# Two transformer layers on one core: which of two score streams has the fifth PSUM bank

## The chip, the core and the metric

The kernel runs on one core of a Trainium2 chip. The metric is the device time of one execution in microseconds, as the median of several runs. On this core TensorE does the matrix products, VectorE and ScalarE read their results from PSUM, GpSimd does arithmetic in SBUF, and SyncE issues most of the transfers. The kernel uses eight PSUM banks of 128 x 512 fp32 values, and one score tile fills a bank.

## What is computed

The reference is a stack of eight layers on a tensor of 8 x 512 x 256, each added to its input after a layer norm: a multi-head attention with a decay matrix, a routed layer, a multi-head attention with rotary embedding, a routed layer, a single-head causal attention, a routed layer with capacity, a multi-head attention with latent keys and values and rotary embedding, and a routed layer with capacity. The change concerns the rotary and the latent layer, with 16 heads of 16 dimensions:

```
scores = einsum('bqhd,bkhd->bhqk', q, k) * scale
attn = softmax(scores, axis=-1)
out = einsum('bhqk,bkhd->bqhd', attn, v)
```

The latent layer has the same lines with `k = (x @ w_dk + b_dk) @ w_uk + b_uk` and `v` likewise, and `q = x`.

## The kernel before, in words

All three multi-head layers (decay, rope, latent by the names in the profile) are built by `mha_layer`, one program for each engine, written out by hand with semaphores. A layer runs over 8 batches. A batch has 16 heads in four groups of four, and for each head 4 x 4 blocks of 128 queries by 128 keys.

The softmax needs the maximum of each query's scores before the exponentials, and the exponentials are wanted with keys on the partitions, so that the value product can use them. So every score is computed twice, in two streams:

- A tiles (`max_scores`, line 1493, tensor `scores_q`, in code `psA`): 128 queries by 512 keys of one head. VectorE reduces each to its maxima (`maxima`, line 1757). Four small VectorE operations (`split_maxima`) and a transpose turn the maxima of a group into three bf16 rows, and SyncE writes them under the queries.
- B tiles (`exp_scores`, line 1506, tensor `scores_k`, in code `psB`): 128 keys by 512 queries, with 99 rows in the product, so that the maxima are already subtracted. ScalarE writes their exponentials to SBUF (line 1671). After four of them `value_sums` (line 1537) multiplies them by the values.

A batch is a body of 64 steps. In step s TensorE issues the B matmul of tile s, then the A matmul of the tile that is 28 ahead (tile k of a batch stands in step k - 28, or in step k + 36 of the batch before), then, where s % 4 is 2, the eight value matmuls of four tiles before, and at the steps listed in the table `USES` one of the other products (projections of the next batch, transposes, output projection). The other engines go through the same 64 steps in their own programs. VectorE has maxima in each, and between them: splitting (steps 4, 20, 36, 52), head scaling (`normalise_heads`), two output additions with their statistics (`add_out`, steps 44 and 46), rotary shuffles and products (`rotate`, `products`; steps 6 to 9, 21, 22, 24, 25) and normalisation of a batch two ahead (steps 56 to 59). ScalarE has one exponential in each step and, between them, copies out of PSUM. The order is thus fixed by hand; only the waits decide when.

The eight banks in a layer: three for A, two for B, one for the value sums, two for all other products. In the decay layer the third A bank holds other scores, so that its A tiles have two banks in turn. The waits that go with the rings:

- the A matmul of tile k waits until the maximum of the last tile in the same bank has ended (`A_LAST`, semaphore `a_done`): three tiles back in the rope and latent layers, two in decay;
- the B matmul of tile s waits until the exponential of tile s - 2 has ended (`exp_done`).

The weight load and the matmul of such a product stand behind the wait, and so does all that follows on TensorE.

Before the first step of a layer stand a prologue for batch 0 and 28 A tiles in a row: the 16 of group 0, the transposed maxima, 12 of group 1. In the last body there are A tiles only up to step 35.

Of the kernel before, what the change touches and what calls it, by code (L numbers as in the profile page):

```python
# [8 lines left out]
F32, BF16, F16 = mybir.dt.float32, mybir.dt.bfloat16, mybir.dt.float16  # L9
I32, U32 = mybir.dt.int32, mybir.dt.uint32  # L10
ALU, ACT, AX = mybir.AluOpType, mybir.ActivationFunctionType, mybir.AxisListType

P = 128
NB, S, D = 8, 512, 256
# [1116 lines left out]
def mha_layer(nc, g, ins, decay, scale, project_q, biased, aside=(), results=None):  # L1131
# [52 lines left out]
    SPLIT_AT = [[SPLIT_BEFORE]] * 4  # L1184
    ASIDE_AT = 5

    A_RING = 2 if decay else 3
    A_BANK = [a % A_RING for a in range(63)] + [1]
    A_LAST = [max(i for i in range(-64, a) if A_BANK[i % 64] == A_BANK[a]) for a in range(64)]
    ROW_DMAS = NV  # L1190
    PSLOTS = 3 if decay else 2
# [44 lines left out]
    with ExitStack() as ctx:  # L1236
        def sb(name, shape, dt):
            return ctx.enter_context(nc.sbuf_tensor(f"{g['layer']}_{name}", shape, dt))

        def sem(name):  # L1240
            return nc.alloc_semaphore(f"{g['layer']}_{name}")

        psA = ctx.enter_context(nc.psum_tensor(f"{g['layer']}_scores_q", [P, 3, S], F32))
        psB = ctx.enter_context(nc.psum_tensor(f"{g['layer']}_scores_k", [P, 2, S], F32))
        psO = ctx.enter_context(nc.psum_tensor(f"{g['layer']}_out_heads", [P, S], F32))
        psM = ctx.enter_context(nc.psum_tensor(f"{g['layer']}_work", [P, 2, S], F32))

# [3 lines left out]
        f, fc = sb("f", [P, 2, S], F32), sb("fc", [P, 2, S], F32)  # L1251
        rr = sb("rr", [P, RING, S], F32)
        parts = sb("parts", [P, RING, 3, S], BF16)
        QS = sb("QS", [99, NV, 2, 8, S], BF16)
        KS = sb("KS", [99, NV, 2, 8, S], BF16)
        probs = sb("probs", [P, PSLOTS, 4, S], F32)
# [38 lines left out]
        b_ready, exp_done = sem("b_ready"), sem("exp_done")  # L1295
# [138 lines left out]
        def _(pe):  # L1434
# [61 lines left out]
            def exp_scores(b, s):  # L1496

                grp, kt, h = s // 16, s // 4 % 4, s % 4
                c, hh = grp // 2, 4 * (grp % 2) + h
                if s % 16 == 0:  # L1500
                    pe.wait_ge(rows_loaded, (b * 4 + (grp + 1)) * (16 * ROW_DMAS))
                if not (isinstance(b, int) and b * 64 + s < 2):
                    pe.wait_ge(exp_done, b * 64 + (s - 1))
                keys = slice(kt * P, (kt + 1) * P)
                if not decay:
                    last = pe.matmul(psB[:, s % 2, :], KS[:, 0, c, hh, keys], QS[:, 0, c, hh, :], start=True, stop=True)  # L1506
                else:
                    end = (kt + 1) * P
                    last = pe.matmul(psB[:, s % 2, 0:end], KS[:, 1, c, hh, keys], QS[:, 0, c, hh, 0:end],  # L1509
                                     start=True, stop=True)  # L1510
                    if end < S:
                        last = pe.matmul(psB[:, s % 2, end:S], KS[:, 0, c, hh, keys], QS[:, 1, c, hh, end:S],  # L1512
                                         start=True, stop=True)
                last.then_inc(b_ready, 1)
                if decay and h == 3:

                    kk = s // 4
                    if not (isinstance(b, int) and b * 16 + kk < 1):
                        pe.wait_ge(merged, b * 16 + kk)
                    for i in range(4):  # L1520
                        hh = 4 * (grp % 2) + i
                        last = pe.matmul(psA[:, 2, i * P:(i + 1) * P], KS[:, 0, c, hh, keys], QS[:, 1, c, hh, keys],
                                         start=True, stop=True)
                    last.then_inc(e_ready, 1)
# [61 lines left out]
        def _(act):  # L1586
# [43 lines left out]
            def middle_part(nb, j):  # L1630

                act.wait_ge(r1_done, nb * NCH + (j + 1))
                wait_parts(act, nb, j)
                act.copy(parts[:, (nb * NCH + j) % RING, 1, :], rr[:, (nb * NCH + j) % RING, :]).then_inc(p1_done, 1)
# [23 lines left out]
            def take_heads(b, grp):  # L1658

                act.wait_ge(pv_done, b * 16 + (4 * grp + 4))  # L1660
                n = b * 4 + grp
                act.copy(Osb[:, :], psO[:, :]).then_inc(o_taken, 1)

            def body(tag, b):
                for s in range(64):
                    grp, o = divmod(s, 16)
                    kk, h = s // 4, s % 4
                    if h == 0 and not (isinstance(b, int) and b * 16 + kk < PSLOTS):
                        act.wait_ge(pv_done, b * 16 + kk - PSLOTS + 1)
                    act.wait_ge(b_ready, b * 64 + (s + 1))  # L1670
                    act.activation(probs[:, (b * 16 + kk) % PSLOTS, h, :], psB[:, s % 2, :], ACT.Exp, scale=scale).then_inc(  # L1671
                        exp_done, 1)
                    if decay and h == 3:
                        act.wait_ge(e_ready, b * 16 + (kk + 1))
                        act.activation(psA[:, 2, :], psA[:, 2, :], ACT.Exp, scale=scale).then_inc(e_exp, 1)
                    if o == PV_AT + 1:
                        if grp:
                            take_heads(b, grp - 1)
                        elif tag != "first":
                            take_heads(b - 1, 3)  # L1680
                    for at, name in USES:
                        if at + 1 == s and name in ORDER[tag] and name in BY_ACT:
                            nb = b - 1 if name in PREV else b + 1 if name in PRO + ["mT0"] else b
                            take(tag, b, nb, name)
                    if tag != "last":
                        for j in range(NCH):
                            if MIDDLE_AT[j] == s:
                                middle_part(b + 1, j)

            body("first", 0)  # L1690
            for b in range(1, NB - 1):
                body("mid", b)
            body("last", NB - 1)
            take_heads(NB - 1, 3)
            for name in ("aT0", "aT1"):
# [555 lines left out]
def hybrid_stack(nc, w, out):  # L2251

    with ExitStack() as ctx:
# [19 lines left out]
        with layer("decay"):  # L2273
            mha_layer(nc, g, decay, True, 1.0 / D ** 0.5, True, False, clears(g))
# [4 lines left out]
        with layer("experts1"):  # L2279
            routed_layer(nc, g, experts_a, False, then=lambda results: named(  # L2280
                "rope", mha_layer, rope, False, HD ** -0.5, True, False, (), results))
        with layer("experts2"):
            routed_layer(nc, g, experts_a, False, then=lambda results: named("causal", single_head_layer, causal, results))
        with layer("experts3"):
            routed_layer(nc, g, experts_b, True, then=lambda results: named(
                "latent", mha_layer, latent, False, HD ** -0.5, False, True, (), results))
# [79 lines left out]
```

## Time and profile before

| | us |
|---|---|
| three runs | 3036.17, 3039.98, 3040.39 |
| median | 3039.98 |
| the profiled execution | 3031.28 |
| its span | 3029.5 |
| busy: TensorE / VectorE / ScalarE / GpSimd | 2546.7 / 2046.1 / 1598.1 / 847.9 |
| maxima of the rope layer, 512, VectorE (line 1757) | 333.9 |
| exponentials of the rope layer, 512, ScalarE (line 1671) | 294.6 |
| first to last B matmul, rope | 944.5 to 1470.9 |
| first to last B matmul, latent | 2201.5 to 2707.0 |

The profile is that of one execution, with times from the start of its span. PE is TensorE's matmuls, PEld its weight loads, DVE VectorE, ACT ScalarE. A matmul's record is its latency, so that records of matmuls overlap and a busy TensorE is not one at its peak. "[0.53 <-ACT rope_probs L1671]" behind a row says that the engine was idle for 0.53 us before it and that an exponential released it. PEclk is the granted clock, 1.00 for the upper of its two levels (2.4 GHz) and 0.50 for the lower (1.2 GHz). Neighbouring instructions of a kind stand in one row, "x4" for four, with the time from the first one's start to the last one's end.

### The profile page before, as it was taken

Reading aid. Unit: us, or ns where it says so; the run is one execution under the profiler, and the core shown is the slowest. Engines: PE = TensorE matmul, PEld = TensorE weight load, DVE = VectorE, ACT = ScalarE, POOL = GpSimd, SP = SyncE. Lnnn points to the kernel's source line nnn. Section 1 sums busy time; section 2 is a strip of 40 time slices with the busy share of each in tenths; the row PEclk is TensorE's granted clock in tenths of the full one; section 3 lists DMA queues with packets and bytes.
Section 4 is the critical chain, followed back from the end, with each engine's and each line's share of the span. In section 5 each row is a group of like instructions: output and inputs, shape, how many; then the busy total and the mean of one; then the engine's idle time right before and its main releaser. Section 6 shows DMA issues by size and latency. Waiting matters only on the chain. (4 is left out here: it accounts for less than half of the span.)

```text
span 3029.5 us, 42284 instructions
## 1 busy us (share of the span) xinstructions
PE 2546.7 (84%) x13780; PEld 1312.6 (43%) x13780; DVE 2046.1 (68%) x5208; ACT 1598.1 (53%) x3040; POOL 847.9 (28%) x775
## 2 busy tenths in 40 slices
PE   4799999997677999999766796788599999986887
PEld 2344434444552333333454565455233333335555
DVE  4788888885658888888453545666588888853333
ACT  2477767776434766666633332453167776651221
POOL 0333322220442322232044003344134443304111
PEclk7799999999887999999988995899699999995999
DMA  7565555551363332322144004543522333304231
GB/s 240 179 187 179 178 182 169 179 152 48 111 197 108 116 95 85 95 85 85 48 140 151 1 1 163 199 152 146 165 85 85 110 105 102 95 25 164 83 122 56
DMA packets 216976, 368.44 MB, mean 122 GB/s; under 512 B 21545, under 2 KB 172844, under 8 KB 212024
## 3 DMA queue, kind: packets, MB, share of 16 engines
q1 hardware_dynamic: 201224, 316.33, 32.9%
q0 software_dynamic: 15536, 49.41, 4.7%
q8 instruction: 113, 1.85, 0.3%
q14 instruction: 103, 0.84, 0.1%
HBM read 189.03 MB, written 176.23 MB: 121 GB/s over the span
## 5 line engine op out<-in xcount | busy, mean ns | idle before, releaser
L1754 DVE CUSTOM_DVE_ANT_0 decay_junk<-decay_scores_q,decay_corr 128x512 bf16<-128x512 f32 x512 | 338.3, 685 | 93.6 <-PE decay_scores_q L1493 91.5
L1757 DVE TENSOR_REDUCE rope_mx<-rope_scores_q 128x1 f32<-128x512 f32 x512 | 333.9, 685 | 90.4 <-PE rope_scores_q L1493 90.0
L1671 ACT ACTIVATE decay_probs<-decay_scores_k 128x512 f32<-128x512 f32 x512 | 294.6, 597 | 179.2 <-PE decay_scores_k L1512 145.5
L1671 ACT ACTIVATE rope_probs<-rope_scores_k 128x512 f32<-128x512 f32 x512 | 294.6, 600 | 167.0 <-PE rope_scores_k L1506 165.8
L1757 DVE TENSOR_REDUCE latent_mx<-latent_scores_q 128x1 f32<-128x512 f32 x512 | 330.3, 684 | 70.0 <-PE latent_scores_q L1493 69.5
L1671 ACT ACTIVATE latent_probs<-latent_scores_k 128x512 f32<-128x512 f32 x512 | 294.8, 600 | 151.5 <-PE latent_scores_k L1506 149.6
L1493 PE MATMUL decay_scores_q<-decay_KS,decay_QS 96*128 96x512 bf16 x512 | 204.1, 399 | 46.6 <-DVE decay_mx L1754 33.3
L1493 PE MATMUL rope_scores_q<-rope_KS,rope_QS 96*128 96x512 bf16 x512 | 201.1, 395 | 21.5 <-DVE rope_mx L1757 12.5
L1493 PE MATMUL latent_scores_q<-latent_KS,latent_QS 96*128 96x512 bf16 x512 | 200.8, 394 | 21.6 <-DMA latent_QS<-latent_parts_dram 12.3
L1506 PE MATMUL latent_scores_k<-latent_QS,latent_KS 99*128 99x512 bf16 x512 | 196.9, 386 | 6.0 <-ACT latent_probs L1671 3.5
L1506 PE MATMUL rope_scores_k<-rope_QS,rope_KS 99*128 99x512 bf16 x512 | 197.2, 387 | 4.5 <-ACT rope_probs L1671 2.7
L1509 PE MATMUL decay_scores_k<-decay_QS,decay_KS 99*128 99x384 bf16 (+3 forms) x512 | 156.4, 306 | 7.9 <-ACT decay_probs L1671 3.2
L1537 PE MATMUL decay_out_heads<-decay_probs,decay_Vaug 128*32 128x512 f32 x1024 | 139.0, 615 | 0.8 <-DVE decay_probs L1766 0.8
L1537 PE MATMUL rope_out_heads<-rope_probs,rope_Vaug 128*32 128x512 f32 x1024 | 136.4, 605 | 0.7 <-ACT rope_probs L1671 0.7
L1537 PE MATMUL latent_out_heads<-latent_probs,latent_Vaug 128*32 128x512 f32 x1024 | 136.4, 605 | 0.7 <-ACT latent_probs L1671 0.7
L1506 PEld LDWEIGHTS latent_scores_k<-latent_QS,latent_KS 99*128 99x128 bf16 x512 | 49.0, 97 | 182.5 <-ACT latent_probs L1671 138.1
L1506 PEld LDWEIGHTS rope_scores_k<-rope_QS,rope_KS 99*128 99x128 bf16 x512 | 49.1, 97 | 181.8 <-ACT rope_probs L1671 149.0
L741 ACT ACTIVATE experts4x_hT<-experts4x_inner 128x512 f16<-128x512 f32 x64 | 38.2, 597 | 161.6 <-PE experts4x_inner L653 161.6
L1509 PEld LDWEIGHTS decay_scores_k<-decay_QS,decay_KS 99*128 99x128 bf16 x512 | 49.3, 97 | 167.3 <-ACT decay_probs L1671 77.3
L1324 POOL TENSOR_TENSOR rope_sh<-rope_sh,rope_tab 128x512 f32<-128x512 f32 x28 | 35.5, 1267 | 304.9 <-DVE rope_fc L1731 304.9
L653 PE MATMUL experts4x_inner<-experts4x_xT,experts4x_w 128*128 128x512 f16 x384 | 95.0, 409 | 30.0 <-DVE experts4x_hT L850 28.5
L653 PE MATMUL experts3x_inner<-experts3x_xT,experts3x_w 128*128 128x512 f16 x384 | 93.6, 404 | 28.3 <-DVE experts3x_hT L850 26.8
(419 smaller groups left out, 5482.4 us busy)
## 6 DMA issues: line engine op xcount, KB each, us to landing
decay_parts_dram<-decay_parts SPq DMA_DIRECT2D x64, 384.0 KB, 3.1
decay_KS<-decay_parts_dram SPq DMA_DIRECT2D x64, 384.0 KB, 6.2
decay_QS<-decay_parts_dram SPq DMA_DIRECT2D x64, 384.0 KB, 7.0
decay_parts_dram<-decay_parts SPq DMA_DIRECT2D x64, 256.0 KB, 3.2
experts3x_w<-in_w_dram SPq DMA_DIRECT2D x16, 1024.0 KB, 10.6
weight_parts<-experts3x_w SPq DMA_DIRECT2D x8, 2048.0 KB, 7.3
experts4x_w<-weight_parts SPq DMA_DIRECT2D x8, 2048.0 KB, 7.9
experts_xin<-dispatched SPq DMA_DIRECT2D x96, 128.0 KB, 3.4
```

Of the source, the lines that this page charges most:

```text
L653: last = pe.matmul(psH[:, (n * FC + f) % 3, :], w1s[p][wp][:, c, f * P:(f + 1) * P], xT[:, p, xp, c, :], start=(c + wp + xp == 0), stop=(c ...
L741: act.activation(hT[:, 0, f, :], psH[:, (n * FC + f) % 3, :], ACT.Relu).then_inc(h_high, 1)
L1324: eng.tensor_tensor(sh[:, j % 2, :], sh[:, j % 2, :], tab[:, 1, :], ALU.mult).then_inc(sin_done, 1)
L1493: pe.matmul(psA[:, A_BANK[k], :], QS[0:96, 0, c, hh, qt * P:(qt + 1) * P], KS[0:96, NV - 1, c, hh, :], start=True, stop=True).then_inc(a_r ...
L1506: last = pe.matmul(psB[:, s % 2, :], KS[:, 0, c, hh, keys], QS[:, 0, c, hh, :], start=True, stop=True)
L1509: last = pe.matmul(psB[:, s % 2, 0:end], KS[:, 1, c, hh, keys], QS[:, 0, c, hh, 0:end], start=True, stop=True)
L1537: last = pe.matmul(psO[32 * h:32 * h + 32, :], Vaug[:, b % 2, kt, 4 * grp + h, :], probs[:, (b * 16 + kk) % PSLOTS, h, :], start=(kt == 0) ...
L1671: act.activation(probs[:, (b * 16 + kk) % PSLOTS, h, :], psB[:, s % 2, :], ACT.Exp, scale=scale).then_inc(exp_done, 1)
L1754: dve.tensor_tensor_reduce(junk[:, a % 2, :], psA[:, A_BANK[k], :], corr[:, qt, :], 1.0, -3.0e38, ALU.mult, ALU.max, mx[:, grp % 2, qt, h: ...
L1757: dve.tensor_reduce(mx[:, grp % 2, qt, h:h + 1], psA[:, A_BANK[k], :], AX.X, ALU.max).then_inc(a_done, 1)
```

## The change

In the rope and latent layers the A tiles get two banks and the B tiles three. The number of banks in all stays at five, and the decay layer keeps its rings (two and two, with the fifth for its other scores). A matmul of tile s now waits for the exponential of tile s - 3, and an A matmul of tile k for the maximum of tile k - 2. B's bank is counted over all batches (64 is no multiple of 3). On each engine the instructions and their order are the same as before, and the semaphores that an instruction waits for too; only the values waited for and the banks differ.

```diff
-    A_RING = 2 if decay else 3
+    A_RING = 2
+    B_RING = 2 if decay else 3
     A_BANK = [a % A_RING for a in range(63)] + [1]
     A_LAST = [max(i for i in range(-64, a) if A_BANK[i % 64] == A_BANK[a]) for a in range(64)]
...
-        psA = ctx.enter_context(nc.psum_tensor(f"{g['layer']}_scores_q", [P, 3, S], F32))
-        psB = ctx.enter_context(nc.psum_tensor(f"{g['layer']}_scores_k", [P, 2, S], F32))
+        psA = ctx.enter_context(nc.psum_tensor(f"{g['layer']}_scores_q", [P, 5 - B_RING, S], F32))
+        psB = ctx.enter_context(nc.psum_tensor(f"{g['layer']}_scores_k", [P, B_RING, S], F32))
...
-                if not (isinstance(b, int) and b * 64 + s < 2):
-                    pe.wait_ge(exp_done, b * 64 + (s - 1))
+                if b * 64 + s >= B_RING:
+                    pe.wait_ge(exp_done, b * 64 + s - B_RING + 1)
                 keys = slice(kt * P, (kt + 1) * P)
                 if not decay:
-                    last = pe.matmul(psB[:, s % 2, :], KS[:, 0, c, hh, keys], QS[:, 0, c, hh, :], start=True, stop=True)
+                    last = pe.matmul(psB[:, (b * 64 + s) % B_RING, :], KS[:, 0, c, hh, keys], QS[:, 0, c, hh, :], start=True, stop=True)
...
-                    act.activation(probs[:, (b * 16 + kk) % PSLOTS, h, :], psB[:, s % 2, :], ACT.Exp, scale=scale).then_inc(
+                    act.activation(probs[:, (b * 16 + kk) % PSLOTS, h, :], psB[:, (b * 64 + s) % B_RING, :], ACT.Exp, scale=scale).then_inc(
```

## Rows read from the trace of the kernel before

**Rows 1.** Busy time, clock and transfers of the middle batches: rope, latent.
```profile
core 0: us, PE busy (x) PEld busy (x) DVE busy (x) ACT busy (x) POOL busy (x), PEclk, DMA share, GB/s
975.00:1425.00 450.00, 441.84 (x2333) 168.93 (x2332) 366.18 (x764) 309.01 (x572) 144.81 (x130) 1.00 0.31 96
2225.00:2675.00 450.00, 439.32 (x2394) 167.05 (x2393) 384.31 (x822) 317.57 (x586) 159.17 (x136) 1.00 0.32 99
```

**Rows 2.** Waits from 975 to 1425 (rope): total us, times, longest.
```profile
PEld rope_scores_k L1506 <- ACT rope_probs L1671: 121.8, 185, 0.9
...
PEld rope_scores_q L1493 <- DVE rope_mx L1757: 10.8, 25, 1.1
```

**Rows 3.** Waits from 2225 to 2675 (latent).
```profile
PEld latent_scores_q L1493 <- DVE latent_mx L1757: 17.9, 32, 1.1
```

**Rows 4.** Timeline, rope, steps 47 to 52: start, us, engine, line, operation.
```profile
1198.55 0.38 PE L1493 MATMUL rope_scores_q<-rope_KS,rope_QS 96*128 96x512 bf16 x1
...
1198.75 2.17 ACT L1671 ACTIVATE rope_probs<-rope_scores_k 128x512 f32<-128x512 f32 x4 [0.94 <-PE rope_scores_k L1506]
...
1198.99 0.38 PE L1493 MATMUL rope_scores_q<-rope_KS,rope_QS 96*128 96x512 bf16 x1
...
1199.40 0.10 PEld L1506 LDWEIGHTS rope_scores_k<-rope_QS,rope_KS 99*128 99x128 bf16 x1 [0.53 <-ACT rope_probs L1671]
...
1199.63 0.38 PE L1493 MATMUL rope_scores_q<-rope_KS,rope_QS 96*128 96x512 bf16 x1
...
1200.36 2.48 DVE L1757 TENSOR_REDUCE rope_mx<-rope_scores_q 128x1 f32<-128x512 f32 x4
...
1201.10 0.39 PE L1493 MATMUL rope_scores_q<-rope_KS,rope_QS 96*128 96x512 bf16 x1 [0.81 <-DVE rope_mx L1757]
...
1202.64 0.38 PE L1493 MATMUL rope_scores_q<-rope_KS,rope_QS 96*128 96x512 bf16 x1
...
1203.06 1.29 DVE L1757 TENSOR_REDUCE rope_mx<-rope_scores_q 128x1 f32<-128x512 f32 x2 [0.23 <-PE rope_scores_q L1493]
```

**Rows 5.** Timeline, rope, steps 23 to 25.
```profile
1240.84 0.38 PE L1493 MATMUL rope_scores_q<-rope_KS,rope_QS 96*128 96x512 bf16 x1
...
1242.13 0.38 PE L1493 MATMUL rope_scores_q<-rope_KS,rope_QS 96*128 96x512 bf16 x1
...
1242.58 1.28 DVE L1757 TENSOR_REDUCE rope_mx<-rope_scores_q 128x1 f32<-128x512 f32 x2
```

**Rows 6.** Timeline, rope, steps 60 to 62.
```profile
1210.48 1.88 DVE L1757 TENSOR_REDUCE rope_mx<-rope_scores_q 128x1 f32<-128x512 f32 x3
...
1211.22 0.10 PEld L1493 LDWEIGHTS rope_scores_q<-rope_KS,rope_QS 96*128 96x128 bf16 x1 [0.23 <-DVE rope_mx L1757]
```

**Rows 7.** Timeline, latent, step 12.
```profile
2471.96 1.27 DVE L1757 TENSOR_REDUCE latent_mx<-latent_scores_q 128x1 f32<-128x512 f32 x2
2472.08 0.38 PE L1493 MATMUL latent_scores_q<-latent_KS,latent_QS 96*128 96x512 bf16 x1
```

**Rows 8.** Timeline, rope, last body, steps 47 to 52.
```profile
1458.84 0.60 PE L1506 MATMUL rope_scores_k<-rope_QS,rope_KS 99*128 99x512 bf16 x2
...
1459.92 0.88 PE L1506 MATMUL rope_scores_k<-rope_QS,rope_KS 99*128 99x512 bf16 x2 [0.47 <-ACT rope_probs L1671]
...
1461.72 0.60 PE L1506 MATMUL rope_scores_k<-rope_QS,rope_KS 99*128 99x512 bf16 x2
```

**Rows 9.** Timeline, starts of decay (two rows) and rope (one).
```profile
85.13 1.22 PE L1493 MATMUL decay_scores_q<-decay_KS,decay_QS 96*128 96x512 bf16 x2 [0.18 <-DVE decay_mx L1754]
...
86.53 1.22 PE L1493 MATMUL decay_scores_q<-decay_KS,decay_QS 96*128 96x512 bf16 x2 [0.18 <-DVE decay_mx L1754]
...
927.77 6.66 DVE L1757 TENSOR_REDUCE rope_mx<-rope_scores_q 128x1 f32<-128x512 f32 x11
```

**Rows 10.** Busy time and clock as in rows 1: rope's start, decay's middle.
```profile
927.77:934.43 6.66, 6.66 (x12) 1.15 (x11) 6.66 (x13) 0.77 (x2) 0.00 (x0) 0.50 0.77 217
392.90:396.30 3.40, 2.21 (x18) 0.96 (x15) 3.32 (x12) 1.75 (x4) 0.00 (x0) 0.99 1.05 289
396.30:399.70 3.40, 3.40 (x17) 0.78 (x15) 2.09 (x7) 1.48 (x3) 0.00 (x0) 0.50 0.75 184
```

More of the change, by code:

```diff
@@ L1501, in exp_scores @@
                     pe.wait_ge(rows_loaded, (b * 4 + (grp + 1)) * (16 * ROW_DMAS))
-                if not (isinstance(b, int) and b * 64 + s < 2):
-                    pe.wait_ge(exp_done, b * 64 + (s - 1))
+                if b * 64 + s >= B_RING:
+                    pe.wait_ge(exp_done, b * 64 + s - B_RING + 1)
                 keys = slice(kt * P, (kt + 1) * P)
                 if not decay:
-                    last = pe.matmul(psB[:, s % 2, :], KS[:, 0, c, hh, keys], QS[:, 0, c, hh, :], start=True, stop=True)
+                    last = pe.matmul(psB[:, (b * 64 + s) % B_RING, :], KS[:, 0, c, hh, keys], QS[:, 0, c, hh, :], start=True, stop=True)
                 else:
                     end = (kt + 1) * P
-                    last = pe.matmul(psB[:, s % 2, 0:end], KS[:, 1, c, hh, keys], QS[:, 0, c, hh, 0:end],
+                    last = pe.matmul(psB[:, (b * 64 + s) % B_RING, 0:end], KS[:, 1, c, hh, keys], QS[:, 0, c, hh, 0:end],
                                      start=True, stop=True)
                     if end < S:
-                        last = pe.matmul(psB[:, s % 2, end:S], KS[:, 0, c, hh, keys], QS[:, 1, c, hh, end:S],
+                        last = pe.matmul(psB[:, (b * 64 + s) % B_RING, end:S], KS[:, 0, c, hh, keys], QS[:, 1, c, hh, end:S],
                                          start=True, stop=True)
```

## Prediction

> **What bounds the kernel now.** Only the rotary and the latent layer are touched, so I read the stretches of their middle batches first. In 450 us of each the TensorE records cover 442 and 439 us, VectorE 366 and 384, ScalarE 309 and 318, and the granted clock is 1.00, its upper level [rows 1]. A matmul's record is its latency (0.38 us) while the next one starts 0.22 us later, so the busy column hides short waits; starts have to be read. The view of the waits, taken for the same stretches, shows who holds the weight loads: those of the exponentials' scores (I call such a tile B) sat idle for ScalarE for 121.8 us in 185 waits, those of the maxima's scores (a tile A) for VectorE for 10.8 us in 25 waits in the rotary layer [rows 2] and 17.9 us in 32 in the latent one [rows 3]. Read like that the bank goes where the waiting is. But a load that waits 0.53 us (at 1199.40) costs TensorE little: the A matmul before it started at 1198.99, the pitch is 0.22, so B could have started at 1199.21 and loses 0.19 [rows 4]. And the small number for A is small because A has the third bank. What counts is how far VectorE is behind when the A matmuls start, and the timeline shows that.
>
> **Prices, from [rows 4].** A's start to its maximum's start, VectorE being free: 1202.64 to 1203.06, 0.42 us. A maximum takes 0.68 us; back to back they follow at 0.60 (2.48 us for four). From its end to the matmul that waited for it: 1200.36 + 0.68 = 1201.04, matmul at 1201.10, 0.06. Four exponentials take 2.17 us, at 0.52, one alone 0.60. With two banks a pair of A therefore needs 0.42 + 0.69 + 0.06 = 1.17 us, and a pair of B, now, about 0.42 + 0.60 + 0.06 = 1.08.
>
> The instructions keep their order on every engine and their number, and no DMA moves. What changes is three things: which exponential a B matmul waits for (three tiles back instead of two), which maximum an A matmul waits for (two back instead of three), and bank numbers, which cost nothing. What is queued behind a waiting A on TensorE is everything: the next B, hence ScalarE, and the value sums. Each place where VectorE is late is one term.
>
> **a, the two output additions (step 49).** VectorE comes back from the additions and their statistics to its maxima at 1200.36, with the tiles that were issued at 1198.55, 1198.99 and 1199.63 waiting in three banks. The fourth A matmul waits for the first of these maxima and starts at 1201.10, after 0.81 us of idle [rows 4]. With two banks the third (1199.63) waits for the same end, 1201.10, and the fourth for the next maximum, 0.60 later, at 1201.70. VectorE itself loses nothing, since its next tiles are there in time. So TensorE leaves this place 0.60 later than now, not 1.47 (the wait of the third tile alone). Bounds: 0 if what follows takes it up, 1.47 if the fourth's wait came on top. I take 0.60, as the row shows that the present wait is replaced. Six batches (1 to 6) in each of two layers: 12 x 0.60 = 7.2 us.
>
> **b, the normalisation (steps 56 to 62).** VectorE puts a piece of normalisation before each maximum, and an A matmul waits for it again at 1211.22: the three maxima from 1210.48 include the one that releases it, 1210.48 + 0.68 + 0.06 [rows 6]. With two banks it is the next maximum, 0.60 later, on a VectorE that place a has made late too. Between 0 (VectorE catches up between) and 0.60; I take 0.60, as VectorE is busy without a gap there. Bodies 0 to 5, two layers: 12 x 0.60 = 7.2 us.
>
> **c, the rotations (steps 24 and 25).** Here nothing waits today. The A matmul of 1242.13 would need the maximum of the tile issued at 1240.84, the first of the pair that starts at 1242.58 after head scaling and a rotary product: 1242.58 + 0.68 + 0.06 = 1243.32 [rows 5]. That is 1.19 us of new wait, and the steps behind it are filled with projections, so nothing waits there that could take it up. Bounds 0.9, if the next burst (below), some ten steps on, gives back 0.2 to 0.3, and 1.19; I take 1.19. Bodies 0 to 6, two layers: 14 x 1.19 = 16.7 us.
>
> **d, latent alone (steps 10 to 12).** The A matmul of 2472.08 would need the first of the two maxima that start at 2471.96: 2471.96 + 0.68 + 0.06 = 2472.70, 0.62 us late [rows 7]. Seven bodies: 4.3 us; bounds 0 and 4.3.
>
> **e, the bursts.** Six times a batch scores follow each other with no projection between (by the table of uses, around steps 19, 31, 35, 47, 51 and 59). There B's wait falls away: 0.19 us, as at 1199.40. But then A is the ring of two, with 1.17 us a pair against 1.08, so the same matmuls wait for VectorE instead, 0.09 longer a pair. Between -0.2 and +0.09 for each burst; I take +0.25 us a batch, since 1.17 is above 1.08: 16 x 0.25 = 4 us. The Trainium skill (Perfetto Trace Analysis, Optimization Strategy) says that the same gap repeating on the engine that should be saturated can mean too few buffers for the next tile. Applied to the most frequent gap that rule gives B the bank and the sum a gain (the first rival's 3017 in place of 3081); the row of 1199.40 agrees that the gap is there, and puts it at 0.19 us.
>
> **The start of each layer.** 28 maxima run there before the first B, at the clock's lower level (0.50) [rows 10]. In the rotary layer eleven of them take 6.66 us, 0.60 each. The decay layer has two A banks already, and its start shows what they do at that clock: a pair of matmuls every 1.40 us (85.13 to 86.53), each pair after a wait for VectorE, 0.70 for each tile [rows 9]. 26 tiles x 0.10 = 2.6 us, two layers 5.2; between 0 (the maxima's rows arrive later anyway) and 5.6.
>
> **The gain at the end of each layer.** In the last body A has ended by step 36, and B is alone with ScalarE: from 1458.84 to 1461.72 four steps take 2.88 us, with 0.47 us of idle in the third's wait [rows 8]. With three banks three B start at once (0, 0.22, 0.45), the fourth when the first exponential ends (0.42 + 0.60 + 0.06 = 1.08; now at 1459.92 + 0.88 - 0.39 - 1458.84 = 1.57). That is 0.49 us a group, four groups, two layers: -3.9 us; between -3.9 and 0.
>
> **The sum.** 7.2 + 7.2 + 16.7 + 4.3 + 4 + 5.2 - 3.9 = +40.7 us. The profiled execution took 3031.28 us (span 3029.5), 8.7 below the median of the three runs, 3039.98, and would take 3072; on the median it is **3081 us**. With every term at its low bound (-16 x 6 x 0.2 = -19 for the bursts, 14 x 0.9 for c, -3.9 for the end, 0 for the others) it is -10, 3030; at its high bound (a at 1.47, e at 0.09 in all six bursts) 17.6 + 7.2 + 16.7 + 4.3 + 8.6 + 5.6 = +60, 3100. The terms hang on one thing, VectorE's lateness, and I take the whole low end for one rival.
>
> **Rivals.** *Faster: B's bank is the scarce one.* If VectorE's idle fifth (366 of 450 us busy) let it catch up before the A matmuls need its bank, a to d would be 0 and the bursts would give back 6 x 0.2 x 16 = 19 us, the layers' ends 4: -23, 3017 us. It decides at c: the maximum of 1240.84's tile would have to end before 1242.13, and it ends at 1243.26. For it speak 121.8 us against 10.8; against it the rows of a and c. 0.05. This is the time by the rule that the Trainium skill gives (Perfetto Trace Analysis, Optimization Strategy, above).
>
> *No change: the delays are taken up.* TensorE's later waits, for copies and exponentials, shrink by most of what a, b and c add. Then half of c and the starts remain, less the ends: 8.3 + 5.2 - 3.9 - 5 in bursts = +5, 3045. Against it: behind c TensorE runs projections at full pitch. 0.07.
>
> *Much slower: the clock falls.* At a and c TensorE will be idle for about a microsecond or more. In the decay layer, with two banks for each, a stretch with TensorE busy for 2.21 of 3.40 us was followed by one at 0.50 of the clock [rows 10]. Matmuls run at half pace there: half of 3.4, 1.7 us lost each time. After every a and c, 26 places: 26 x 1.7 = 44 on top, 3125. In the two layers now, idle times of 0.81 us leave the clock at 1.00 [rows 1, 4]. 0.10, half of it for a few falls that stay inside my range. The Trainium skill (TensorE: Matmul & The Clock Gate, A second HAM failure mode: psum-queue depth-cycling) tells of a kernel whose turn through PSUM banks idled TensorE so often that its clock went back and forth; by it the time would be this rival's, and the granted clock of 1.00 in both layers as they are speaks against it [rows 1].
>
> **How the numbers follow.** The forecast has 0.78, from 3054 (a, b and d taken up, the bursts even, c at 0.9: 12.6 + 5.2 - 3.9 = 14) to 3100. The range is 3054 to 3106, which leaves out the faster case, the unchanged one and half of the clock's. A measurement of this kernel can tell 0.2%, 6 us, from no change: faster 0.05, within it 0.07, slower 0.88.
>
> **What would show it.** In the profile after: the weight loads of A wait for VectorE for some 30 us in the rotary layer's middle 450 us instead of 10.8, those of B for ScalarE for far less than 121.8; an A matmul at step 25 of each batch starts 1.2 us after its B instead of 0.22; the starts of both layers show pairs at 1.40 us; the ends have three B in a row; each layer is some 20 us longer. I am wrong if step 25 shows no wait, if the layers' lengths stay, or if the granted clock leaves 1.00 in them.

## The result, and the profile after

| | before | after |
|---|---|---|
| median, us | 3040.14 (3036.17 to 3043.47, 8 runs) | 3089.20 (3085.20 to 3095.20, 8 runs) |
| the profiled execution / its span | 3031.28 / 3029.5 | 3086.35 / 3084.6 |
| first to last B matmul, rotary layer | 526.4 | 547.4 |
| first to last B matmul, latent layer | 505.5 | 527.4 |
| first A to first B matmul, rotary / latent | 26.3 / 19.4 | 28.4 / 22.2 |

The changed kernel is slower by 1.6%: the ratio is 1.0163, with an interval of 1.0152 to 1.0174. In the two profiles the layers account for 20.96 + 21.96 + 2.12 + 2.76 = 47.8 us. The medians are 49.1 apart. The two profiled executions are 55.1 apart, because that of before lies 9 us under its median and that of after 3 under its own.

The waits of the rotary layer from 975 to 1425 us come first (engine, line and releaser, then total us, times, longest):

```profile
engine line waited for: us in total, times, longest us
...
PEld rope_scores_k L1507 <- ACT rope_probs L1672: 83.3, 100, 0.8
PEld rope_scores_q L1494 <- DVE rope_mx L1758: 59.2, 87, 2.0
```

B's loads wait 83.3 us instead of 121.8, and A's 59.2 instead of 10.8 [rows 2]. The sum of the two has hardly moved (132.6, now 142.5), while the layer is 21 us longer. Totals of waits don't say which of them holds the kernel.

The busy time of the middle batches follows, and between them stretches of 3.4 us around place a (steps 48 to 51): one in body 2 of the rotary layer, three in body 3, ahead of, during and after a fall of the clock (the first at the same steps as that of body 2), and one during a fall in the latent layer (columns as in [rows 1]):

```profile
1139.63:1143.03 3.40, 1.89 (x12) 0.44 (x10) 3.30 (x9) 1.88 (x4) 0.00 (x0) 1.00 0.67 205
...
1210.40:1213.80 3.40, 1.89 (x12) 0.44 (x11) 3.30 (x9) 1.88 (x4) 0.00 (x0) 1.00 0.64 195
1213.80:1217.20 3.40, 3.40 (x13) 0.76 (x13) 1.28 (x3) 1.21 (x3) 0.00 (x0) 0.50 0.13 36
1217.20:1220.60 3.40, 3.40 (x21) 1.20 (x19) 3.19 (x10) 2.24 (x5) 0.00 (x0) 1.00 0.00 0
...
2353.90:2357.30 3.40, 3.40 (x14) 0.92 (x7) 1.53 (x3) 1.68 (x4) 0.00 (x0) 0.50 0.05 17
975.00:1425.00 450.00, 428.42 (x2236) 167.83 (x2234) 350.83 (x727) 294.52 (x547) 145.86 (x130) 0.99 0.30 93
2235.00:2685.00 450.00, 423.52 (x2252) 162.75 (x2251) 366.62 (x777) 302.05 (x559) 170.74 (x146) 0.99 0.31 95
```

TensorE, VectorE and ScalarE are less busy in the same 450 us than before [rows 1]: VectorE, for which A now waits, has 350.8 us in place of 366.2. It hasn't become the bound by its amount of work; it is late at certain steps. The last two rows also show the granted clock at 0.99 where it was 1.00. Four times between the first and the last B matmul of the two layers it is at 0.50, the lower of its levels, for 3.4 us: from 1213.8 (rotary body 3), 1285.5 (body 4), 1428.9 (body 6) and 2353.9 (latent body 1). Each fall begins in step 50, right behind place a. In the 3.4 us ahead of the first, TensorE's records cover 1.89 us; in the same stretch of body 2 they cover 1.89 us too, and there the clock stays at 1.00.

The timeline of the rotary layer: its start, place c in body 2 (steps 23 to 25), place a in body 2 (steps 49 and 50), the last body from step 56.

```profile
927.32 1.21 PE L1494 MATMUL rope_scores_q<-rope_KS,rope_QS 96*128 96x512 bf16 x2 [7.45 <-DVE rope_mx L1758]
928.72 1.21 PE L1494 MATMUL rope_scores_q<-rope_KS,rope_QS 96*128 96x512 bf16 x2 [0.19 <-DVE rope_mx L1758]
...
1111.55 0.73 DVE L1744 STREAM_SHUFFLE rope_sh<-rope_f 128x512 f32<-128x512 f32 x1
...
1112.24 0.38 PE L1494 MATMUL rope_scores_q<-rope_KS,rope_QS 96*128 96x512 bf16 x1
...
1113.39 0.68 DVE L1732 TENSOR_TENSOR rope_fc<-rope_f,rope_tab 128x512 f32<-128x512 f32 x1
...
1113.55 0.39 PE L1507 MATMUL rope_scores_k<-rope_QS,rope_KS 99*128 99x512 bf16 x1
...
1113.99 1.28 DVE L1758 TENSOR_REDUCE rope_mx<-rope_scores_q 128x1 f32<-128x512 f32 x2
...
1114.73 0.10 PEld L1494 LDWEIGHTS rope_scores_q<-rope_KS,rope_QS 96*128 96x128 bf16 x1 [1.09 <-DVE rope_mx L1758]
1114.73 0.39 PE L1494 MATMUL rope_scores_q<-rope_KS,rope_QS 96*128 96x512 bf16 x1 [0.79 <-DVE rope_mx L1758]
...
1141.35 2.48 DVE L1758 TENSOR_REDUCE rope_mx<-rope_scores_q 128x1 f32<-128x512 f32 x4
1142.09 0.10 PEld L1494 LDWEIGHTS rope_scores_q<-rope_KS,rope_QS 96*128 96x128 bf16 x1 [2.01 <-DVE rope_mx L1758]
1142.09 0.39 PE L1494 MATMUL rope_scores_q<-rope_KS,rope_QS 96*128 96x512 bf16 x1 [1.51 <-DVE rope_mx L1758]
...
1142.68 0.39 PE L1494 MATMUL rope_scores_q<-rope_KS,rope_QS 96*128 96x512 bf16 x1
...
1484.04 0.82 PE L1507 MATMUL rope_scores_k<-rope_QS,rope_KS 99*128 99x512 bf16 x3
...
1486.44 0.82 PE L1507 MATMUL rope_scores_k<-rope_QS,rope_KS 99*128 99x512 bf16 x3
```

- The start: a pair of A matmuls every 1.40 us (927.32, 928.72), each behind a wait, as in the decay layer [rows 9].
- Place c: the A matmul of step 25 starts 1.18 us after its B (1113.55, 1114.73). The maximum that releases it is the first of the pair of 1113.99, the tile of the matmul of 1112.24.
- Place a: the third A matmul stands idle for 1.51 us, the fourth follows 0.59 later, where before the fourth alone waited 0.81 [rows 4].
- The last body: three B matmuls together, and the next three 2.40 us later (1484.04, 1486.44), where four steps took 2.88 [rows 8].

The starts of all 512 B matmuls, counted from the layer's first, give the difference of after and before by four steps (from the traces, in us; the other steps stand within 0.05):

| steps | 8 to 11 | 12 to 15 | 24 to 27 | 32 to 35 | 48 to 51 | 56 to 59 | 60 to 63 | body |
|---|---|---|---|---|---|---|---|---|
| rotary, body 2 | 0 | 0 | +1.20 | +0.14 | +0.60 | +0.46 | +0.14 | +2.57 |
| rotary, body 3 (a fall) | 0 | 0 | +1.19 | +0.14 | +1.85 | +0.65 | +0.14 | +4.04 |
| latent, body 4 | +0.53 | +0.09 | +1.20 | +0.14 | +0.60 | +0.64 | -0.05 | +3.24 |

### The profile page after: what moved, and what is told of

It is laid out like the page before. It is cut to its first block and busy times, and to the rows that moved or that the text cites. A ratio compares the mean times of both kernels' runs of the same rounds, so it can differ in the third digit from the quotient of the medians.

```text
span 3084.6 us, 42284 instructions
## 1 busy us (share of the span) xinstructions
PE 2558.9 (83%) x13780; PEld 1321.7 (43%) x13780; DVE 2051.8 (67%) x5208; ACT 1594.5 (52%) x3040; POOL 848.5 (28%) x775
## 3 DMA queue, kind: packets, MB, share of 16 engines
q8 instruction: 113, 1.85, 0.2%
## 5 line engine op out<-in xcount | busy, mean ns | idle before, releaser
L653 PE MATMUL experts3x_inner<-experts3x_xT,experts3x_w 128*128 128x512 f16 x384 | 94.5, 407 | 28.4 <-DVE experts3x_hT L850 26.9
L206 PE MATMUL experts_logits_results<-experts_we,experts_xT 128*128 x384 | 111.9, 419 | 7.4 <-DVE experts_y L346 4.8
L1494 PEld LDWEIGHTS latent_scores_q<-latent_KS,latent_QS 96*128 96x128 bf16 x512 | 50.2, 98 | 148.8 <-DVE latent_mx L1758 110.9
```

What stands on the lines that cost most here:

```text
L206: last = pe.matmul(psL[:, n % 2, 0:D], xT[:, n % 2, c, :], we[:, c, bass.ds(at, D)], start=(c == 0), stop=(c == 1))
L653: last = pe.matmul(psH[:, (n * FC + f) % 3, :], w1s[p][wp][:, c, f * P:(f + 1) * P], xT[:, p, xp, c, :], start=(c + wp + xp == 0), stop=(c ...
L1494: pe.matmul(psA[:, A_BANK[k], :], QS[0:96, 0, c, hh, qt * P:(qt + 1) * P], KS[0:96, NV - 1, c, hh, :], start=True, stop=True).then_inc(a_r ...
```

## The experiments

The places are named as in the prediction: a (steps 48 to 51), b (56 to 62), c (24 to 27). "Per body" is the difference of B's starts as in the table above, in bodies 1 to 6. Every time is set against runs of the kernel before on the same chip, whose medians lay between 3037.65 and 3042.30; so small differences between two lines of the table are read from the ratios or from B's starts.

| run | A / B banks, edit | median, us | ratio to before (95%) |
|---|---|---|---|
| e1 | 2 / 2 | 3094.74 | 1.0168 (1.0151 to 1.0185) |
| e2 | 2 / 3, fourth rotation later | 3098.24 | 1.0187 (1.0171 to 1.0203) |
| e3 | 2 / 3, normalisation earlier | 3109.04 | 1.0226 (1.0209 to 1.0243) |
| e4 | 2 / 3, output projection earlier | 3073.89 | 1.0105 (1.0086 to 1.0124) |
| e5 | 2 / 3, third rotation earlier | 3110.71 | 1.0228 (1.0208 to 1.0248) |
| e12 | e5, GpSimd's part listed later | 3101.01 | 1.0200 (1.0186 to 1.0214) |
| e10 | 2 / 3, third rotation short | 3080.11 | 1.0136 (1.0121 to 1.0152) |
| e11 | 3 / 2, third rotation short | 3039.18 | 1.0002 (0.9991 to 1.0012) |
| e7 | 2 / 3, edits of e4 and e5 | 3095.04 | 1.0174 (1.0151 to 1.0197) |
| e8 | 3 / 2, edits of e4 and e5 | 3044.59 | 1.0009 (0.9999 to 1.0020) |
| e6 | 3 / 2, edit of e4 | 3038.55 | 0.9985 (0.9972 to 0.9998) |
| e9 | 3 / 2, as e6 in bodies 1 to 6, five banks at the end | 3023.63 | 0.9958 (0.9944 to 0.9972) |

**One half of the change: A loses its bank, B gets none.**

```diff
-    B_RING = 2 if decay else 3
+    B_RING = 2
```

> Two banks for each stream, the fifth bank unused: the change without what it gives to the exponentials' scores. Theory A (the maxima's lost third bank is the whole cost, through VectorE's lateness at a few places of a batch): those places stay, the ends of the layers give back 3.9 us, the bursts stay, since a pair of A tiles needs 1.17 us and a pair of B tiles 1.08: 3093 us, 3088 to 3100. Theory B (the third bank of B, or the other bank numbers, cost something themselves): clearly below 3089, towards 3040.

As expected. Bodies 0 to 6 of the rotary layer run as in the kernel after, to 0.01 us; the last bodies are 1.97 and 1.98 longer (0.49 in steps 48, 56 and 60, 0.28 in 4, 0.22 in 40), and the falls of the clock are at the same four steps. So the third bank of B is worth 4 us in all, in the last bodies, and nothing in bodies 1 to 6 (0.02 at most where the clock hasn't fallen); A's lost bank is the whole loss.

**Place c: which work makes VectorE late?** The prediction laid it to "the rotations (steps 24 and 25)", the fourth of a batch. That one was moved three steps on, with the ScalarE and GpSimd work behind it (here and below the rotary layer's line of the table; the latent layer's is changed alike):

```diff
-        ROTATE_AT, MIDDLE_AT = [6, 9, 21, 24], [13, 17, 28, 32]
+        ROTATE_AT, MIDDLE_AT = [6, 9, 21, 27], [13, 17, 28, 35]
```

> The changed kernel, with the last rotation of a batch (VectorE shuffle and product) three steps later, at steps 27 and 28 instead of 24 and 25, where projections keep TensorE busy, and the later parts of it three steps later too. Theory A: the wait of 1.19 us at step 25 goes, in 14 bodies, with nothing in its place: 3089 - 16.7 = 3072 us, 3068 to 3078, and steps 24 to 27 take what they took before the change. Rival (the two-bank ring is slower on every tile, wherever VectorE's other work stands): 3089.

A miss. Steps 24 to 27 didn't move (0.01 at most in any body), and steps 36 to 43 became 0.82 to 0.85 slower. The fourth rotation isn't the cause: in the rows of place c the maximum that releases A starts right behind head scaling and the product of the third rotation (1113.39), whose shuffle stood in front of the maximum before it (1111.55).

The third rotation (steps 21 and 22) was then moved in front:

```diff
-        ROTATE_AT, MIDDLE_AT = [6, 9, 21, 24], [13, 17, 28, 32]
+        ROTATE_AT, MIDDLE_AT = [6, 9, 14, 24], [13, 17, 28, 32]
```

> The changed kernel, with the third rotation of a batch (VectorE shuffle and product) at steps 14 and 15 instead of 21 and 22. The run with the last rotation moved left the wait of step 25 as it was, so what VectorE has between the maxima of tiles 50 and 51 is under suspicion: head scaling (step 22) and that third rotation's product. Theory A: without the shuffle and the product, 1.2 us, the maximum of tile 51 ends about when the A matmul of step 25 is issued; the wait of 1.19 us goes in 14 bodies: 3089 - 16.7 = 3072 us, 3068 to 3078. Rival (head scaling alone makes VectorE late, as it waits there for its transposes): a wait of 0.6 us or more stays: 3080 to 3089.

A miss again, though c moved: steps 24 to 27 lost 0.67 in each body in which the clock stayed there, but steps 20 to 23 took 0.81 more in the rotary layer, and steps 16 to 23 2.5 more in the latent one, and there the clock falls at step 25 in bodies 2 to 6, whose steps 24 to 27 took 0.95 more. To see c alone, without moving anything, the same rotation was left in its place and made short, in the kernel after and in the kernel before. These two kernels leave out 480 of its 512 columns, so their output is wrong:

```diff
+                    n = 32 if tag != "pre" and j == 2 else S
...
-                    dve.stream_shuffle(sh[:, j % 2, :], src, [i ^ 8 for i in range(32)]).then_inc(rot_done, 1)
+                    dve.stream_shuffle(sh[:, j % 2, 0:n], src[:, 0:n], [i ^ 8 for i in range(32)]).then_inc(rot_done, 1)
...
-                                products(j)
+                                products(j, 32 if j == 2 else S)
```

> The kernel after, with the third rotation of each body (shuffle in step 21, product in step 22, both on VectorE) done on 32 of its 512 columns, so that a quarter to a third of the layers' rotated keys are wrong; every instruction, wait and step stays. The two instructions take 0.6 us each in the kernel after. My theory: they are what makes VectorE late at place c (step 25, where the A matmul of tile 53 starts 1.18 us after its B). With them short, the maximum of tile 51 starts about 1.0 us earlier, and that wait falls from 1.18 to 0.2 or less: steps 24 to 27 lose 0.9 to 1.2 us in each of bodies 0 to 6 of both layers, 13 to 17 us in all, and the time is some 3074 us (3069 to 3078), with no step made slower. Rival one: the lateness comes from head scaling and the maxima, and the wait stays over 0.8: 3086 or more. Rival two: VectorE's relief also empties places a and b, which makes it 3065 or less.

> The kernel before with the same short third rotation. With three banks for A no matmul waits at step 25, so by my theory the relief is worth nothing there: the steps 24 to 27 stay within 0.1 us in each body, and the time within 4 us of the kernel before (3036 to 3044). Rival: shorter work on VectorE shortens the layers wherever it is placed, and this kernel gains the same 13 to 17 us as the other (3025).

Place c in body 2 of the first of them (timeline):

```profile
1117.65 0.19 DVE L1745 STREAM_SHUFFLE rope_sh<-rope_f 128x32 f32<-128x32 f32 x1
...
1118.96 0.18 DVE L1732 TENSOR_TENSOR rope_fc<-rope_f,rope_tab 128x32 f32<-128x32 f32 x1
1119.06 1.28 DVE L1759 TENSOR_REDUCE rope_mx<-rope_scores_q 128x1 f32<-128x512 f32 x2
...
1119.41 0.39 PE L1507 MATMUL rope_scores_k<-rope_QS,rope_KS 99*128 99x512 bf16 x1
...
1119.80 0.10 PEld L1494 LDWEIGHTS rope_scores_q<-rope_KS,rope_QS 96*128 96x128 bf16 x1 [0.30 <-DVE rope_mx L1759]
1119.80 0.39 PE L1494 MATMUL rope_scores_q<-rope_KS,rope_QS 96*128 96x512 bf16 x1
```

The shuffle takes 0.19 in place of 0.73, the product 0.18 in place of 0.68, and A starts 0.39 us after its B instead of 1.18. Steps 24 to 27 lose 1.01 to 1.02 in each of the fourteen bodies, 14 us, and in the bodies without a fall in either run no other step moves by more than 0.01 (but for 0.05 in the first steps of the rotary layer). The kernel before, with the same edit, shows 0.00 there in every body and the same time (1.0002). The third rotation is thus shown to be the cause of 1.02 of c's 1.19, and only with two banks does it cost anything. By the ratios the time is some 8 us shorter and not 14: in the profiled execution, whose layers are 10.5 shorter, the clock fell seven times, at step 50, instead of four. The expectation had left that out, and missed its range by 2 us.

**Why the moves missed.** The four VectorE operations of a split take 0.17 us each. In the moved version they don't (timeline, rotary body 2, VectorE and GpSimd):

```profile
1111.71 1.16 POOL L1338 TENSOR_TENSOR rope_rr<-rope_fc,rope_parts 128x512 f32<-128x512 f32 x1
1112.28 0.62 DVE L1778 TENSOR_SCALAR rope_mp<-rope_mx 128x16 bf16<-128x16 f32 x1
1112.83 1.16 POOL L1343 TENSOR_TENSOR rope_parts<-rope_rr,rope_parts 128x512 bf16<-128x512 f32 x1
1112.93 1.09 DVE L1780 SCALAR_TENSOR_TENSOR rope_mr<-rope_mx,rope_mp 128x16 f32<-128x16 f32 x1
1114.05 0.17 DVE L1783 CAST rope_mp<-rope_mr 128x16 bf16<-128x16 f32 x1
```

GpSimd's operation ends at 1112.87, VectorE's at 1112.90; the next at 1113.99, VectorE's at 1114.02. The earlier rotation has brought GpSimd's five operations on its result into the time of the split. Was it that, or VectorE's own share, that made the move miss? GpSimd's part was listed at its old steps again:

```diff
-                            if ROTATE_AT[j] + SUMS_LATER == s:
+                            if (21 if j == 2 and not decay else ROTATE_AT[j]) + SUMS_LATER == s:
```

> The kernel with the third rotation at steps 14 and 15 (the one that took 3110.7), but GpSimd's five operations on that rotation stay at step 23 and after, where they stood in the kernel after. My theory of that miss: it wasn't VectorE's share of the rotation that cost the 0.8 us at steps 20 to 23 (rotary) and the 2.5 us at steps 16 to 23 (latent), but GpSimd's operations, which came to lie beside the split of the maxima: its four small operations, 0.17 us each elsewhere, lasted 0.62, 1.09, 0.17, 0.17 (rotary) and 0.46, 0.18, 1.02, 1.08 (latent), and each long one ended when a GpSimd operation ended. With GpSimd's work back in its place the four are at 0.17 again, steps 16 to 23 stand within 0.2 us of the kernel after in each body, steps 24 to 27 lose 0.7 to 1.2 us in bodies 0 to 6, and the time is 3070 to 3083, say 3077, with a few falls of the clock still in it. Rival: VectorE's rotation itself has no room at steps 14 and 15, steps 16 to 23 still lose 0.6 or more, and the time is over 3095.

A miss that tests less than was meant. GpSimd's program has no step in time: it waits for data alone, so a later place in its list let the five operations start at 1115.26, as soon as the one ahead had ended, and not at step 23. They still lay beside the split:

```profile
1115.26 1.27 POOL L1325 TENSOR_TENSOR rope_sh<-rope_sh,rope_tab 128x512 f32<-128x512 f32 x1
...
1116.60 1.27 POOL L1327 TENSOR_TENSOR rope_fc<-rope_fc,rope_sh 128x512 f32<-128x512 f32 x1
1116.70 1.20 DVE L1780 SCALAR_TENSOR_TENSOR rope_mr<-rope_mx,rope_mp 128x16 f32<-128x16 f32 x1
```

Now it is the second operation that ends at 1117.90, 0.03 after GpSimd's 1117.87. Steps 20 to 23 still cost 0.76 in the rotary layer (0.81), and steps 16 to 23 1.47 in the latent one (2.5). The version with the split free of GpSimd wasn't tried, and its time is open.

**Place b: normalisation to an earlier place.**

```diff
-    NORMALISE_AT = 56
+    NORMALISE_AT = 56 if decay else 27
```

> The changed kernel, with the normalisation of a later batch at steps 27 to 30 instead of 56 to 59 (rotary and latent layers alone). Theory A: the term of steps 56 to 63, 0.60 us in 12 bodies, goes: 3089 - 7 = 3082 us, 3077 to 3086; in the latent layer more, since VectorE's lateness there also makes waits with three banks. Rival (every tile): 3089.

A miss by 27 us. Place b gave back 0.37 of its 0.60 in the rotary layer and 1.0 to 1.2 in the latent one, but the new place took 0.77 and 2.9, and the clock falls eight times (six at step 50, two at step 34). The likely cause is again in the durations; these are the normalisations of the latent layer from 2235 to 2685 (count, then busy us and mean ns of one), first of the kernel after:

```profile
L1718 DVE TENSOR_SCALAR latent_xn<-X 128x128 f32<-128x128 f32 x48 | 15.4, 388 | 0.0
```

and of this run:

```profile
L1718 DVE TENSOR_SCALAR latent_xn<-X 128x128 f32<-128x128 f32 x48 | 39.6, 889 | 0.0
```

At steps 27 to 30 they lie beside GpSimd's work on the rotations. In the run that moved the fourth rotation it is the third operation of a split, 371 ns in the mean of 26 instead of 175, every fourth one over 1 us and so 0.85 longer: likely the same cause for the 0.82 to 0.85 lost there. No run took GpSimd's work away from these places.

**Place a: the output projection away from the output additions.**

```diff
...
-        BEGIN = {"k0": 3, "q0": 5, "k1": 11, "q1": 13, "v0": 25, "v1": 28, "Wo0": 41, "Wo1": 44}
+        BEGIN = {"k0": 3, "q0": 5, "k1": 11, "q1": 13, "v0": 29, "v1": 31, "Wo0": 25, "Wo1": 27}
...
```

> The changed kernel, with the output projection at steps 25 to 28, ahead of the value projection (then 29 to 32), instead of 41 to 45, so that VectorE's two output additions fall between steps in which TensorE has projections. Theory A: the term of steps 48 to 51, 0.60 us in 12 bodies, goes, and with it the four falls of the clock in the middle of the two layers (some 1.4 us each): 3089 - 7.2 - 5.4 = 3077 us, 3068 to 3084; the rotation at steps 24 and 25 may cost more, as the additions come right behind it. Rival for the clock (its falls are not tied to that wait): they stay, about as many, at other steps. Rival (every tile): 3089.

The time is as expected; the size per body isn't. A body without a fall is 1.07 shorter and not 0.60, since the moved projections take 4.25 off steps 40 to 51 and put 3.18 on steps 24 to 35. Bodies in which the clock had fallen are 2.2 to 2.5 shorter, and the first and the last ones 0.6 to 1.5 longer. No fall is left in the bodies of either layer (columns as in [rows 1]):

```profile
975.00:1425.00 450.00, 434.60 (x2272) 169.42 (x2268) 357.74 (x747) 300.19 (x559) 147.16 (x131) 1.00 0.32 97
2240.00:2690.00 450.00, 429.76 (x2297) 164.76 (x2296) 372.62 (x794) 304.96 (x565) 170.87 (x146) 1.00 0.32 98
```

With the additions no longer at steps 44 to 46, the idle time ahead of A's matmul in step 49 of rotary body 2 is 0.13 us instead of 1.51.

**The two moves together, with two banks for A and with three.**

> The changed kernel with both moves: output projection at steps 25 to 28, third rotation at 14 and 15. Theory A: the two terms are separate, so 3074 - 16.7 = 3057 us, 3050 to 3066, 0.4 to 0.6% above the kernel before: what is left is the start (5.2), the normalisation, the latent steps 10 to 12 and the bursts, less the ends. Rival: the additions at steps 27 and 29 need the time that the rotation frees, and the wait stays in part: 3066 to 3074.

> The kernel before (A three banks, B two) with both moves. Theory A: with three banks the third rotation made no wait, so within 3 us of the run with the projection alone, and 13 to 21 us under the changed kernel with both moves (start 5.2, normalisation 7.2, latent steps 4.3, bursts 4, ends -3.9: 16.8). Rival (B's third bank is worth something once VectorE's lateness is gone): less than 8 us under it, or above it.

Both missed by the earlier rotation, which costs with three banks too (0.6 to 0.7 per body against the run with the projection alone). The distance between the rings is 50 us here, as between the kernels before and after: these two moves don't absorb the lost bank.

**Three banks for A, with the projection moved.**

> The kernel before (A three banks, B two), with the output projection at steps 25 to 28. Theory A: the A matmul that waits 0.81 us today at step 50 of bodies 1 to 6 waits no more; some of it comes back as waits for exponentials, 0.25 us in one more burst, and VectorE's additions next to the rotation may cost up to 0.5: between -14 and -4 us against the kernel before, likeliest -8 (0.997). Rival: VectorE's work is only moved, and the additions make waits of the same size at steps 27 to 31: within 2 us of before.

Some 4 us faster, the least that was expected. The middle bodies gain 0.82 each, but the first bodies lose 1.1 and 1.4 and the last 2.15 and 2.2. So the projection keeps its old place in the first and the last body, and B gets what it can use without taking it from A: in the last body, from step 40 on, where A has ended, all five banks in turn.

```diff
...
+            i = (s - TAIL) % 5
+            return psA[:, i, :] if i < 3 else psB[:, (i - 3) % 2, :]
...
-                    for at, name in USES:
+                    for at, name in (MID_USES if tag == "mid" else USES):
...
```

> The kernel before (three banks for A, two for B) with two edits: in bodies 1 to 6 the output projection stands at steps 25 to 28 and the value projection at 29 to 32, while the first and the last body keep their places; and in the last body, from step 40 on, where A has ended, B has all five banks in turn. The move alone was worth 0.82 us in each middle body and was given back in the first (1.1 and 1.4) and the last (2.15 and 2.2). If that loss belongs to the two bodies' own tables, it is gone: 12 x 0.82 = -9.8. The tail: -0.49 in three groups, as the third bank gave in the kernel after, and -0.2 in one, in each layer, -3.4, and a little more with five. Together some -14, 3027 us (3021 to 3032). Rival: the first and last bodies lose by what stands in their neighbours, and only the tail is new: -3.7 - 3.4 = -7, 3033 to 3036.

As expected, and faster than both kernels, by 0.4% against the kernel before (0.9958). The bodies 1 to 6 gain 0.81 to 0.83, the last 2.65 in each layer (0.81 in steps 48, 56 and 60, 0.22 in 40; 0.49 each was expected). Its last body (timeline, TensorE):

```profile
1457.32 0.39 PE L1525 MATMUL rope_scores_q<-rope_QS,rope_KS 99*128 99x512 bf16 x1
1457.54 0.59 PE L1525 MATMUL rope_scores_k<-rope_QS,rope_KS 99*128 99x512 bf16 x2
1457.97 0.38 PE L1525 MATMUL rope_scores_q<-rope_QS,rope_KS 99*128 99x512 bf16 x1
...
1459.39 0.60 PE L1525 MATMUL rope_scores_q<-rope_QS,rope_KS 99*128 99x512 bf16 x2
```

Four B matmuls stand in a row, two of them in A's banks, and the group takes 2.07 us instead of 2.88.

## Why the prediction was right, and where it wasn't

The direction, the places and nearly all sizes held; two things were missing from the sum of +40.7, and one cause was named wrongly.

- **What counts is how far VectorE is behind.** Right, and shown from both sides: B's third bank is worth 4 us (e1), and a shorter VectorE at c gives 1.02 per body with two banks and 0.00 with three (e10, e11).
- **a**, 0.60 a body: measured 0.60 in the bodies without a fall. TensorE leaves later by one maximum, and the 1.51 of idle in front of the third tile don't come on top.
- **b**, 0.60: 0.59 to 0.61 over steps 56 to 63 in the bodies 0 to 5 without a fall. Moving it (e3) gave back part of it.
- **c**, 1.19: measured 1.19 to 1.20 in fourteen bodies. The working used the right rows, "head scaling and a rotary product", but the heading gave the work to "the rotations (steps 24 and 25)"; it is the third one, of steps 21 and 22 (e2, e10).
- **d**, 0.62: 0.61 to 0.64 over steps 8 to 15 in bodies 1 to 6. **Starts**, 5.2: 2.1 + 2.8 = 4.9.
- **e**, +0.25 a batch: 0.18 in the rotary layer and 0.21 in the latent one. The size is near by luck: the working put it on six bursts of a batch, and nearly all of it stands in steps 32 to 39.
- **The ends**, -3.9: e1 measures B's third bank at 1.97 + 1.98 there. That sum, too, is met in part by luck: three groups of four steps gave the 0.49, not four, and 0.28 and 0.22 came in steps 4 and 40. And the last bodies are only 1.03 and 1.11 shorter, as A's lost bank costs 0.1 to 0.2 in each of five groups of four steps up to 35, 0.9 a layer, which the sum had left out.
- **The clock.** "I am wrong if ... the granted clock leaves 1.00 in them": it did, four times, each behind a. Those bodies' steps 48 to 51 cost 1.25 to 1.46 more (rotary; 0.83 in the latent one, with 0.44 in the next four), 5.3 us together, where the rival put 1.7 on each of 26 places. The sum had none; the chance for "a few falls" stood inside the range. The step that failed is the idea that a and c would weigh alike: with the order as it was, all four falls follow a. No profile of a kernel with three banks for A (before, e6, e8, e9, e11) shows a fall between the first and the last B matmul of these layers.
- **The waits.** A's loads were to wait "some 30 us" in the rotary layer and waited 59.2. The forecast counted each place's new wait of TensorE once; the view counts each load from the end of the one before it, so at place a it shows 2.01 us where TensorE leaves 0.60 later.
- **The rivals.** B's bank wasn't the scarce one, so the rival's 3017 didn't come; the runs put the time at 3089. By the Trainium skill (Perfetto Trace Analysis, Optimization Strategy) a consistent gap can mean too few buffers. The gap was there, but the ring behind it was worth 4 us. The rule on cycling through PSUM banks (the Trainium skill, TensorE: Matmul & The Clock Gate, A second HAM failure mode: psum-queue depth-cycling) is borne out in small part: the clock went down behind the longest idle time, four times, not back and forth in every batch.

47.8 measured less 40.7 forecast leaves 7.1: 5.3 from the falls, 1.8 from A in the last bodies. The rest cancels, which is luck: the bursts, the starts and d came out some 1.8 lower together, and two places that the sum had at nothing, steps 40 to 51 of the first bodies and 56 to 63 of bodies 6, as much higher.

What stays open: why the clock falls in some bodies and not in others that show the same waits to 0.01 us; and why e10, with less waiting, has more falls (seven) than the kernel after.

## What to carry to other kernels

Give a spare buffer to the stream whose consumer is sometimes far behind, not to the one that waits often: a frequent short wait in a stream that another engine limits anyway may give back next to nothing when it goes (here 4 us of 3040). Price it by asking, at each step where the consumer does other work, when the tile that frees the ring would be done. Where a stream ends early, its buffers can serve the other one for the rest of the layer, at no cost to either.

## What the hardware showed beyond that

A VectorE operation that starts beside a GpSimd operation can be held until that one ends. In the layers of e2, e3, e5, e8 and e12 242 operations of splits, normalisations and rotary products took at least 0.15 us longer than elsewhere, and each ended at a fixed distance behind the end of a GpSimd operation: the splits' operations 0.03 to 0.04 us (0.17 became 0.34 to 1.28), the normalisations 0.13 to 0.15 (0.4 became 0.75 to 1.39), the 512-column products 0.55 (0.68 became 0.86 to 1.50). Maxima, which read PSUM, and shuffles stayed at their 0.6 to 0.7 and 0.73. The Trainium skill (SBUF — State Buffer, Who interferes with whom) says that VectorE and GpSimd share a pair of SBUF ports under an exclusive lock, which a copy, a cast, a tensor-scalar operation or one with two SBUF inputs can need and a reduction doesn't; these durations agree, operation by operation. The misses of e2, e3 and e5 lost their time at the steps in which such operations stand, which makes this their likely cause: a place in the order that is free on VectorE needn't be free while GpSimd works.
